# Two orders of copies in an interleaved FFN and attention kernel, and one more step held back

**Trace summary.** One profiled execution on the slowest core, in us unless ns is written; L12 is line 12 of the kernel. 1 busy time (PEld: TensorE's weight loads), 2 busy tenths in 40 slices (PEclk: granted clock), 3 DMA queues, 4 the chain that ended last, 5 costly groups with the idle time before them and its releaser, 6 DMA issues.

```text
span 389.9 us, 6177 instructions; the slowest of 8 cores (385.0 to 389.9 us)
## 1 busy us (share of the span) xinstructions
PE 348.6 (89%) x2358; PEld 245.7 (63%) x2358; DVE 231.4 (59%) x502; ACT 205.2 (53%) x365; POOL 125.6 (32%) x152
## 2 busy tenths in 40 slices
PE   7686988999999998989987899989788998899995
PEld 7445465767587777855443357979533443589994
DVE  1459187876578676278986645473489880153321
ACT  2362824665655555534546555546404778745452
POOL 4232732200001044746232226556400000055653
PEclk9999999999999999999999999999999999999999
DMA  7997000000050000810000000007300000000000
GB/s 198 305 260 215 0 2 1 0 2 0 1 71 2 0 0 22 190 32 4 1 4 1 2 0 3 0 2 185 59 0 3 3 5 3 3 0 15 2 2 13
DMA packets 14345, 15.68 MB, mean 40 GB/s; under 512 B 1542, under 2 KB 11318, under 8 KB 14070
## 3 DMA queue, kind: packets, MB, share of 16 engines
q1 hardware_dynamic: 13884, 14.82, 14.9%
q10 hardware_dynamic: 432, 0.47, 0.5%
HBM read 12.61 MB, written 2.67 MB: 39 GB/s over the span
## 4 chain that ended last, share of the span: by engine, by line
PE 44%; DVE 16%; ACT 11%; issue 6%; DMA 4%; POOL 4%; SPq 1%; POOLq 0%; DVEq 0%
PE ps L807 7%; PE ps L809 6%; PE ps L808 6%; PE ps L844 4%; DVE negp L1528 4%; DMA q_all<-qd 4%; PE ps L1011 3%; PE ps L846 3%; PE ps L845 3%; ACT h_hi L1197 3%; PE ps L922 3%; DVE hid L1462 3%; PE ps L979 2%; DVE ps L1522 2%; POOL h_lo L683 2%
## 5 line engine op out<-in xcount | busy, mean ns | idle before, releaser
L683 POOL TENSOR_TENSOR h_lo<-hid,h_hi 128x512 fp32r<-128x512 f32 x64 | 82.1, 1286 | 124.7 <-ACT h_hi L1197 124.7
L1191 ACT ACTIVATE sg<-ps 128x512 f32<-128x512 f32 x88 | 52.7, 599 | 80.9 <-PE ps L809 80.5
L807 PE MATMUL ps<-xn_hi,w_hi 128*128 128x512 f32 (+1 forms) x256 | 92.9, 363 | 2.0 <-DVE hid L1462 1.3
L1462 DVE TENSOR_TENSOR hid<-sg,ps 128x512 f32<-128x512 f32 x88 | 60.0, 681 | 50.9 <-PE ps L809 49.5
L808 PE MATMUL ps<-xn_lo,w_hi 128*128 128x512 f32 (+1 forms) x256 | 86.6, 338 | 0.0
L809 PE MATMUL ps<-xn_hi,w_lo 128*128 128x512 f32 (+1 forms) x256 | 86.4, 337 | 0.0
L1197 ACT CAST h_hi<-hid 128x512 fp32r<-128x512 f32 x96 | 58.9, 614 | 12.3 <-DVE hid L1462 11.4
L807 PEld LDWEIGHTS ps<-xn_hi,w_hi 128*128 128x128 f32 x256 | 48.3, 189 | 16.7 <-issue 7.2
L809 PEld LDWEIGHTS ps<-xn_hi,w_lo 128*128 128x128 f32 x256 | 48.4, 189 | 5.5
L808 PEld LDWEIGHTS ps<-xn_lo,w_hi 128*128 128x128 f32 x256 | 48.5, 189 | 5.2 <-issue 1.2
L844 PE MATMUL ps<-h_hi,w_hi 128*128 128x512 f32 (+1 forms) x128 | 46.8, 365 | 4.7 <-POOL h_lo L683 3.5
(11 more groups left out here) (168 smaller groups left out, 429.5 us busy)
## 6 DMA issues: line engine op xcount, KB each, us to landing
w_raw<-in_Wg SPq DMA_DIRECT2D x4, 512.0 KB, 10.3
w_raw<-in_Wu SPq DMA_DIRECT2D x4, 512.0 KB, 8.0
w_raw<-in_Wd SPq DMA_DIRECT2D x4, 512.0 KB, 10.4
k_all<-kd SPq DMA_DIRECT2D x4, 256.0 KB, 4.6
kd<-k_part SPq DMA_DIRECT2D x2, 384.0 KB, 3.0
q_all<-qd SPq DMA_DIRECT2D x4, 192.0 KB, 6.6
x<-in_hidden SPq DMA_DIRECT2D x2, 256.0 KB, 6.1
rinv<-in_rinv SPq DMA_DIRECT2D x1, 512.0 KB, 9.9
```

Of the source, the lines that this page charges most:

```text
L683: g.tensor_tensor(h_lo[:, k % H_BUFS, :], hid[:, k % 4, :], h_hi[:, k % H_BUFS, :].bitcast(F32), ALU.subtract).then_inc(f["hlo"], 1)
L807: pe.matmul(dst[:, at], w_hi[m][:, w], x_hi[:, tok], start=True, stop=False)
L1191: a.activation(sg[:, k % 2, :], gate_bank(k), ACT.Silu).then_inc(f["gated"], 1)
L1462: v.tensor_tensor(hid[:, k % 4, :], sg[:, k % 2, :], up_bank(k), ALU.mult).then_inc(f["prod"], 1)
```

**Old kernel.**

| what | us |
|---|---|
| median of 3 runs | 391.0 (389.28 to 392.4) |
| profiled execution, its time | 391.7 |
| its slowest core (5), span | 389.9 |
| the other cores | 385.0 to 389.2 |
| TensorE busy, 150 to 190 | 38.35 of 40 |
| TensorE busy, 190 to 236 | 38.84 of 46 |
| TensorE busy, 236 to 278 | 39.40 of 42 |
| TensorE busy, 278 to 337 | 51.93 of 59 |
| TensorE busy, 337 to 390 | 47.05 of 53 |

**Reference program.**

```python
x = x + L0_attn_a(layernorm(x))     # conv, causal cumulative means, GELU block; x is (4, 1024, 128)
x = x + ffn(layernorm(x))           # sum over 8 experts of (silu(x @ wg) * (x @ wu)) @ wd, width 512 each
x = x + attention(layernorm(x))     # 16 heads of 8, causal, ALiBi, softmax, output projection
x = x + ffn(layernorm(x))           # the same FFN once more
```

**Modification.**

- The context of units 0 to 3 is copied out of PSUM (`o_out`) at the place of the last values product of the unit, not one place later; its transpose (`oT`) follows one place sooner too.
- The second tile's links move to sooner places, by one to three; their y copy stays. TensorE's down of step 63 goes ahead of the up of 65. The own-token select (`own`) is an entry of its own behind the statistics, in both projections.
- The low parts of steps 66 and 67 are made by VectorE.
- Steps 75 to 79 are held back (five), and the last transpose of the chain beside them goes from the third to the fourth of them. The maxima ahead of the attention start at place 30 of the stage instead of 33, which is one step.

```diff
-HELD = 4
+HELD = 5
-FIRST_POOL_LOW = CH
+VECTOR_LOW = tuple(range(CH)) + (FIRST_STEP[TILES] + 2, FIRST_STEP[TILES] + 3)
...
-        todo += [(done + 1, 4, "o_out", n), (done + 2, 5, "oT", n)]
+        todo += [(done, 4, "o_out", n), (done + 1, 5, "oT", n)]
...
-PROJ_AT = ((2, "yout"), (4, "yT"), (4, "stats"), (8, "norm"), (13, "xT"), (15, "q"), (16, "k"),
+PROJ_AT = ((2, "yout"), (4, "yT"), (4, "stats"), (5, "own"), (8, "norm"), (13, "xT"), (15, "q"), (16, "k"),
            (17, "rest"), (18, "second"), (21, "v"))
-PROJ_AT_2 = ((2, "yout"), (4, "yT"), (4, "stats"), (7, "norm"), (12, "xT"), (14, "q"), (15, "k"),
-             (16, "rest"), (17, "second"), (20, "v"))
+PROJ_AT_2 = ((2, "yout"), (3, "yT"), (3, "stats"), (5, "own"), (7, "norm"), (10, "xT"), (12, "q"), (13, "k"),
+             (14, "rest"), (14, "second"), (18, "v"))
...
-CHAIN_AT, ALONE_AT = (3, 7, 8, 12, 14), 33
-
-CHAIN_HELD = (0, 0, 3, 6)
+CHAIN_AT, ALONE_AT = (3, 7, 8, 12, 14), 30
+
+CHAIN_HELD = (0, 0, 3, 9)
... GpSimd
-                    if k >= FIRST_POOL_LOW:
+                    if k not in VECTOR_LOW:
... TensorE
                     if k + 1 < k1:
                         gate(k + 1)
+                    if k == FIRST_STEP[TILES]:
+                        down(k - 1)
                     for e in PLACES[PER * k]:
                         entry(*e)
                     if k + 1 < k1:
                         up(k + 1)
                     for e in PLACES[PER * k + 1]:
                         entry(*e)
-                    if k > k0:
+                    if k > k0 and k != FIRST_STEP[TILES]:
                         down(k - 1)
... VectorE
                 if name == "stats":
                     dve.wait_ge(f["xadd"], t + 1)
                     stats(G, x_tile(t), SUB, (t + 1) * SUB, stp, mvp)
-
+                if name == "own":
                     pairs = x_tile(t).rearrange("p (n o d) -> p n o d", o=HALVES, d=D)
...
-                    if k < FIRST_POOL_LOW:
+                    if k in VECTOR_LOW:
                         low(k)
```

More of the change, by code:

```diff
@@ L389, in build @@
         f = {n: sem(f"ff_{n}") for n in
-             "st mv rs norm xT xhi xlo gate up tanh gated prod hhi hlo dn y_done y_part y_out yT xadd".split()}
+             "st mv rs norm xT xhi xlo gate up tanh gated prod hhi hlo_vector hlo_pool dn y_done y_part y_out yT xadd".split()}
         G = {n: sem(f"proj_{n}") for n in
@@ L680, in _ @@
                 for k in range(k0, k1):
-                    if k >= FIRST_POOL_LOW:
+                    if k not in VECTOR_LOW:
                         pool.wait_ge(f["hhi"], k + 1)
                         g.tensor_tensor(h_lo[:, k % H_BUFS, :], hid[:, k % 4, :], h_hi[:, k % H_BUFS, :].bitcast(F32),
-                                        ALU.subtract).then_inc(f["hlo"], 1)
+                                        ALU.subtract).then_inc(f["hlo_pool"], 1)
                     for e in sum(PLACES[PER * k:PER * k + PER], []):
@@ L834, in down @@
                 pe.wait_ge(f["hhi"], k + 1)
-                pe.wait_ge(f["hlo"], k + 1)
+                of_vector = sum(1 for i in VECTOR_LOW if i <= k)
+                if k in VECTOR_LOW:
+                    pe.wait_ge(f["hlo_vector"], of_vector)
+                else:
+                    pe.wait_ge(f["hlo_pool"], k + 1 - of_vector)
                 if k == FIRST_STEP[t] and t:
@@ L1466, in low @@
                 v.tensor_tensor(h_lo[:, k % H_BUFS, :], hid[:, k % 4, :], h_hi[:, k % H_BUFS, :].bitcast(F32),
-                                ALU.subtract).then_inc(f["hlo"], 1)
+                                ALU.subtract).then_inc(f["hlo_vector"], 1)
             def y_add(t):
@@ L1573, in entry @@
                     y_add(i)
-                if name in ("stats", "norm", "xT", "k", "q", "rest"):
+                if name in ("stats", "own", "norm", "xT", "k", "q", "rest"):
                     project(name, i)
```

**Predicted.** TensorE was taken to bound each stretch touched, idling in short waits for other engines' links. Gains of 3.2 + 2.2 - 1.3 = 4.1 us, 3.7 kept, gave 387.3 us, range 385.0 to 390.4.

**After the run.** The edit saved 1.2% of the run time.

The kernel takes 386.1 us after the change (median of 4 runs, 385.66 to 387.4) against 391.43 before (4 runs, 389.28 to 392.4): a ratio of 0.9877, 95% interval 0.9842 to 0.9911. Ratios leave out executions in which one die ran longer at a lower clock, and are not quite the quotients of the medians. The span of the slowest core, again core 5, fell from 389.9 to 384.3 us.

The account below looks back on a forecast made before the run.

Parts of the forecast that it names:

- the sooner copy: Softmax of units 0 to 3: context copy crosses the step's boundary, about 2 us sooner; 3.2 us gained.
- the three long waits and the short one: TensorE's waits for the context copy, softmax of units 0 to 3: gains 1.5, 1.1, 0.5 and 0.1 us.
- some 0.7 us of each long wait: At the transpose, now ahead of the up product: this much stays, where exponentials before the copy end it.
- The second projection: Last store ready about 2.2 us sooner, q lands near 275.9 instead of 278.1; 2.2 us gained.
- wait of 1.6 us for q: Before the first maxima: TensorE, with one step of 2.1 us less ahead, arrives near 274.3; waited 1.2 before.
- GpSimd's low part: Second projection: TensorE's 0.92 us wait for it goes; about as much returns as a wait for the sooner transpose.
- The fifth held step: Held step comes back later, 2.1 us, and fills the 0.81 us wait for the norm: 1.3 us lost.
- The other side: ScalarE and VectorE block on each other, delaying gate functions; projection gains nothing, copy's wait only moves: 392.5 us; over 1% slower, 0.05.

**Why the prediction was right, and where its sizes were off.**

- **The cause.** The gain comes from the place of one 0.35 us copy in ScalarE's order of work, made once for each of four units of attention. Run by itself, the sooner copy with its transpose took 397.7 us where the kernel before took 402.6 on the same chip; with everything of the change except this, it took 402.4. Before, ScalarE did the copy of a unit's context behind the next step's gate function, its cast and two exponentials, at 212.12 us in the case read closely, although the values products that it copies had ended by about 208.3; TensorE stood idle for 1.90 us, until 212.61. After the change the copy starts at 209.55. The prediction named this, counted the three long waits and the short one, and expected some 0.7 us of each long wait to stay, as the transpose now waits ahead of the up product. They stayed as 1.5 us in three waits, the longest 0.7, and the total fell by 3.6 us.

- **The step that was mis-sized.** The prediction put the sooner copy at 3.2 us; on the slowest core that stage became 4.75 us shorter. The waits alone were nearly right: 3.6 us less, and on the two cores that kept their clock the stage became 3.3 us shorter. What was missed is the clock: behind the 1.90 us wait the granted clock was 0.50, half speed, and the products that follow took 2.88 us, against 1.62 us on a core that had the same wait and kept full clock. Six of the eight cores show this before, none after, and on those six the stage became 4.1 to 4.8 us shorter. The Trainium skill, "TensorE: Matmul & The Clock Gate", section "What's actually happening", says that the gate has just two levels, 1.2 and 2.4 GHz, and sets them by how busy the engine has lately been; the window at 0.50 beside windows at 1.00 agrees with it.

- **Not the transpose.** The prediction gave the moves of the copy and of its transpose one price. With the copy moved and the transpose left where it was, the kernel took 397.6 us, no more than with both (397.7), and no wait for the copy was left. The stage was then 1.3 to 1.5 us shorter on all eight cores, so the sooner transpose gave nothing and brought on the 0.7 us waits that the prediction had rightly expected. The Trainium skill, "TensorE: Matmul & The Clock Gate", section "Architectural detail: the array is 16× 32×32, not 1× 128×128", calls ScalarE's queue strict first in, first out. The trace agrees: a copy whose source was ready ran only after the three kinds of work put ahead of it.

- **The second projection.** The prediction had q, which is loaded again from DRAM, land 2.2 us sooner and the first maxima of the attention start with it; on the slowest core that stretch became 1.99 us shorter. It forecast a wait of 1.6 us for q, and the trace has 1.64. It also said that GpSimd's low part would no longer be waited for (0.92 us before) and that about as much would come back at the sooner transpose: 0.69 us there, and 0.45 us that it had not named, at the down product of step 63, which now goes ahead of an up product and so meets GpSimd's low part before it is ready. The forecast took the slowest core's wait for q, 1.21 us before. Six of the eight cores had none before and took 31.7 us for the stretch; the mean of all eight fell from 31.9 to 30.2.

- **The fifth held step.** Holding back one step more was to cost 1.3 us, 2.1 for the step less 0.8 for the wait for the norm that it covers. The stretch from the held steps to the end became 1.53 us longer, with the wait for the norm gone and a new one of 0.20 us for ScalarE's cast. Together, the projection and the held step were to leave 0.9 us; everything but the copy left a ratio of 1.0001, interval 0.9976 to 1.0026. No gain was measured, though the interval just takes in the 0.9.

- **The sum.** Forecast were 4.1 us of gain, of which 3.7 were kept; the medians differ by 5.3 and the ratio of 0.9877 is 4.8 us of 391.4. By stages of the slowest core it is 4.75 + 1.99 - 1.53, and 0.4 in stretches that the sum left out. The surplus over 4.1 is, by size, about the clock's 1.26 us. The range held, but the chances leaned the other way: 0.49 for a change within 1% and 0.46 for the faster kernel that was measured, 1.2%.

- **The other side.** The way to a slower kernel, that engines with more work in single steps block on one another and hold up the gate functions, did not come about: the gate function behind the moved copy started at 209.82 us, against 210.07 before, and the projection did gain. The 392.5 us given for that case is 391.0 and the held step's 1.3, which is 392.3; the other 0.2 has no term.

- **What the change left lying.** With four held steps in place of five, the kernel took 395.9 us where the whole change took 398.3 on the same chip. The sooner load and the step taken from ahead of it work against each other: with both, TensorE stands 1.64 us before q; with the load alone it arrives after q, the projection's stretch is 0.44 us longer and the held one 1.44 us shorter. These explain 1.0 of the 2.4 us, and the mean core at the lower clock (0.90 to 0.93) gains 0.8; the rest is that the slowest core stands less far behind the mean, for a reason that stays open. At full clock the mean cores differ by 0.2 us only. The copy sooner, the transpose late and four held steps were not run together.

**What to carry to other kernels.**

When an engine works through its entries in a fixed order, look at what stands in front of a short operation that another engine waits for; here, moving it past a step's boundary was worth more than all the rest of the schedule's moves. Move the copy alone first, since the product that reads it may do better where it was. Price a wait on TensorE with the slower products behind it too, and compare cores of one execution to get that price: a forecast from the slowest core alone takes its accidents for the rule. When a load is made to land sooner, work that had been pulled from ahead of it should be tried back in its place, since a wait at the load and a longer tail are two costs of the same move.

**What the runs showed of the hardware that had not been expected.**

- The same wait, 1.90 or 1.91 us on all eight cores of one execution, was followed by half clock on six of them and by full clock on two. After a wait of 1.77 us, 12 us later, core 5, one of the six, kept 1.00.
- The same kernel runs at two clocks. In the two traces of the result the granted clock from 50 to 190 us was 1.00 on all cores; on the slowest cores of the six later traces it was 0.81, and the kernel before took 402.6 instead of 391.4 us. In one trace of the whole change four cores had 0.81 and spans of 392.0 to 395.5 us, the four of the other die 1.00 and 380.3 to 385.3. The Trainium skill, "TensorE: Matmul & The Clock Gate", section "Seeing it yourself", tells of a limiter that takes a whole die to 13/16 of the clock when three or more of its cores run dense products. The 0.81 agrees with 13/16 = 0.8125. The rest doesn't always hold here: the result's traces, all eight cores at work, have 1.00, and in some later executions two cores of a die kept their clock alone (spans of 380.8 and 383.5 us at a mean clock of 0.996 or more, beside 393.0 and 393.6 at 0.914 to 0.916). What sets it off on one chip or at one time and not at another is not shown.
